# First pass of a transformer layer issued tile by tile, and softmax division moved to GpSimd

### What does this kernel compute?

```python
def attn(h, ...):                      # h: layer-normed x, [2, 8192, 2048]
    q = h @ wq_comp @ wq_up            # 2048 -> 512 -> 16 heads x 128
    q = rmsnorm(partial_rope(q), q_norm_w)
    k = rmsnorm(partial_rope(h @ wk), k_norm_w)    # one head
    v = h @ wv
    mask = (diff >= 0) & (diff < 512)
    scores = where(mask, einsum('bhtd,bsd->bhts', q, k) / sqrt(128), -1e30)
    probs = softmax(concat([scores, sink], -1), -1)
    a = einsum('bhts,bsd->bhtd', probs[..., :t], v)
    return einsum('btgi,gio->btgo', a, out_w1) @ out_w2

def ffn(x, w1, w2, w3):                # weights to -1, 0, 1 by mean |w|
    return bitlinear(sigmoid(bitlinear(x, w1)) * bitlinear(x, w2), w3)

x = x + attn(layernorm(x)); x = x + ffn(layernorm(x))
```

### Which lines change?

The first pass is one loop over tiles in all engines: each turn transposes tile t+1, multiplies tile t by wk, wv and wq_comp side by side in one packed weight (the normalised tile is the stationary operand, so the 512 wide query part is transposed afterwards), and handles the queries of tile t-8. The weights come in four parts. The tile's scale is issued ahead of the next tile's moments, and two buffers hold the query squares. 20 whole chunks are summed here. In attention the magnitude pieces are 64, one in every second pair, GpSimd does the division in place and writes the sink column, and its loads of out_w stand between these.

```diff
-G1, G2, G3 = 16, 36, 36
+G1, G2, G3 = 20, 32, 36
 GCOL1, GCOL = 2 * NW - G1, G1 + 2 * G2 + G3
...
+LEAD = 4
+QSTEP = 4 + LEAD
...
-    for u in range(2, 11):
+    for u in range(2, NSRC):
         hidden_in(u)
-    weight_in(0)
-    weight_in(1)
-    for j in range(NT):
-        if j + 11 < NSRC:
-            hidden_in(j + 11)
-        if j + 2 < G1:
-            weight_in(j + 2)
+        if u >= 7:
+            weight_in(u - 7)
+    for n in range(NSRC - 7, G1):
+        weight_in(n)
...
-    for k in range(3, 32):
-        e.wait_ge(K.s_wo, 4 * (k - 2))
-        if k == 11:
-            left(2)
-        if k == 19:
-            left(3)
-        right(k)
+    e.wait_ge(K.s_neg, 1)
+    for m in range(NPAIR + 1):
+        if m < NPAIR:
+            for q in (2 * m, 2 * m + 1):
+                if q >= 3:
+                    e.wait_ge(K.s_exp, q - 2)
+                e.tensor_copy(out=K.f32(O_SC + q % 3 * 1284 + 1280, 1),
+                              in_=K.sinkb[:, q % 16:q % 16 + 1]
+                              ).then_inc(K.s_snk, 1)
+        if m:
+            pr = (m - 1) % 2 * 2
+            e.wait_ge(K.s_rl, m)
+            for a in range(2):
+                pv = K.bf(O_P + (2 * m - 2 + a) % 6 * 642, 640)
+                e.tensor_scalar(out=pv, in0=pv,
+                                scalar1=K.rl[:, pr + a:pr + a + 1],
+                                scalar2=None, op0=ALU.mult
+                                ).then_inc(K.s_nm, 1)
+        if m >= 4 and m % 4 == 0 and m // 4 + 2 < 32:
+            k = m // 4 + 2
+            e.wait_ge(K.s_wo, m)
+            if k == 11:
+                left(2)
+            if k == 19:
+                left(3)
+            right(k)
...
+    def product_in(u):
+
+        e.wait_ge(K.s_ptev, PTI["x", u, 1] + 1)
+        if u:
+            e.wait_ge(K.s_kvev, u)
+        for kc in range(NKC):
+            if u == 0 and kc % 4 == 0:
+                e.wait_ge(K.d_w[kc // 4], 16)
+            x = K.bf(O_LNT + u % 2 * 2048 + kc * 128, 128)
+            if u >= 4:
+                e.matmul(K.bank(2), x, K.bf(O_W + kc * 768, 512),
+                         start=(kc == 0), stop=(kc == NKC - 1))
+            m = e.matmul(K.bank(3, 0, 256), x,
+                         K.bf(O_W + kc * 768 + 512, 256),
+                         start=(kc == 0), stop=(kc == NKC - 1))
+        m.then_inc(K.s_kv, 1)
...
-    for u in range(4):
-        x_transposes(u)
-    block(0)
-    for u in range(4, 8):
-        x_transposes(u)
-        if u == 5:
-            k_transposes(0)
-    block(1)
-    for j in range(NT):
-        queries(j, 0)
-        queries(j, 1)
-        if j:
-            q_transposes(j - 1)
-        if j % 4 == 0:
-            k_transposes(j // 4 + 1)
-        if j + 8 < NSRC:
-            x_transposes(j + 8)
-        if j % 4 == 3 and j < NT - 1:
-            block(j // 4 + 2)
-    q_transposes(NT - 1)
+    for t in range(-1, NT + QSTEP):
+        j = t - QSTEP
+        if t + 1 < NSRC:
+            x_transposes(t + 1)
+        if 0 <= t < NSRC:
+            product_in(t)
+        for hf in range(2):
+            if 0 <= j:
+                q_transposes(j, hf)
+            if 0 <= j + 1 < NT:
+                queries(j + 1, hf)
+        if 4 <= t < NSRC:
+            c_transposes(t)
+        if t >= 5 and t % 4 == 1 and (t - 5) // 4 < NCH:
+            k_transposes((t - 5) // 4)
...
+    def c_evict(u):
+        n = PTI["c", u, 0]
+        e.wait_ge(K.s_pt, n + 1)
+        if u >= 10:
+            e.wait_ge(K.s_q, 2 * (u - 9))
+        e.activation(out=K.bf(O_Q1T + u % 6 * 512, 512),
+                     in_=K.bank16(n % 2)[:, 0:512], func=AF.Copy
+                     ).then_inc(K.s_ptev, 1)
...
+    def product_evict(u):
+
+        b, c = u // 4, u // 4 % 2 * 4 + u % 4
+        e.wait_ge(K.s_kv, u + 1)
+        if u >= 4:
+            if u >= 6:
+                e.wait_ge(K.s_pt, PTI["c", u - 2, 0] + 1)
+            e.activation(out=K.bf(O_Q1 + u % 2 * 512, 512), in_=K.bank(2),
+                         func=AF.Copy).then_inc(K.s_c1, 1)
+        e.activation(out=K.bf(O_V + u * 128, 128),
+                     in_=K.bank(3, 128, 128), func=AF.Copy)
+        if b >= 2:
+            e.wait_ge(K.s_kn, b - 1)
+        e.activation(out=K.f32(O_KRAW + c * 256, 128),
+                     in_=K.bank(3, 0, 128), func=AF.Copy)
+        if u:
+            e.wait_ge(K.s_kvev, u)
+        e.activation(out=K.f32(O_KSQ, 128), in_=K.bank(3, 0, 128),
+                     func=AF.Square, accum_out=K.krs[:, c:c + 1]
                      ).then_inc(K.s_kvev, 1)
...
-        if n:
-            e.wait_ge(K.s_red, n)
-        e.activation(out=K.f32(O_SQ, 1024)
+        if n >= 2:
+            e.wait_ge(K.s_red, n - 1)
+        e.activation(out=K.f32(O_SQ + hf * 2048, 1024)
...
+    for t in range(-1, NT + QSTEP):
+        j = t - QSTEP
+        if t + 1 < NSRC:
+            x_evict(t + 1)
+        if 0 <= j:
+            q_squares(j, 0)
+            q_squares(j, 1)
+        if 0 <= t < NSRC:
+            product_evict(t)
+        if t + 3 < NSRC:
+            normalise(t + 3)
+        if 0 <= j:
+            q_evict(j)
+        if 4 <= t < NSRC:
+            c_evict(t)
+        if t >= 4 and t % 4 == 0 and t // 4 <= NCH:
+            k_deviation(t // 4 - 1)
+        if t >= 5 and t % 4 == 1 and (t - 5) // 4 < NCH:
+            k_evict((t - 5) // 4)
+        if t + 4 < NSRC:
+            x_deviation(t + 4)
...
-        if m < NPAIR and m * 9 // 16 != (m + 1) * 9 // 16:
-            n = m * 9 // 16
+        if m % 2 == 0 and m // 2 < 2 * G2:
+            n = m // 2
...
-    for u in range(6):
-        x_moments(u + 1)
-        x_scale(u)
-    k_rope(0)
-    k_sums(0)
-    k_scale(0)
-    for u in range(6, 10):
-        x_moments(u + 1)
-        x_scale(u)
-    k_rope(1)
-    for j in range(NT):
-        if j % 4 == 0:
-            k_sums(j // 4 + 1)
-        q_rope(j, 0)
-        if j % 4 == 0:
-            k_scale(j // 4 + 1)
-        q_rope(j, 1)
-        q_sums(j, 0)
-        q_sums(j, 1)
-        if j + 10 < NSRC:
-            x_scale(j + 10)
-            if j + 11 < NSRC:
-                x_moments(j + 11)
-        magnitude(j)
-        if j % 4 == 3 and j < NT - 1:
-            k_rope(j // 4 + 2)
+    x_moments(1)
+    x_scale(0)
+    x_moments(2)
+    x_scale(1)
+    for t in range(-1, NT + QSTEP):
+        j = t - QSTEP
+        if 0 <= j:
+            q_rope(j, 0)
+        if t + 3 < NSRC:
+            x_scale(t + 3)
+        if 0 <= j:
+            q_rope(j, 1)
+            q_sums(j, 0)
+            q_sums(j, 1)
+        if t + 4 < NSRC:
+            x_moments(t + 4)
+        if t >= 4 and t % 4 == 0 and t // 4 <= NCH:
+            k_rope(t // 4 - 1)
+            k_scale(t // 4 - 1)
+        if 0 <= t - 4 < G1:
+            magnitude(t - 4)
...
-        e.tensor_copy(out=K.f32(sc + 1280, 1), in_=K.sinkb[:, hh:hh + 1])
...
-    def normalised(m):
+    def inverse(m):
         e.wait_ge(K.s_exp, 2 * m + 2)
         pr = m % 2 * 2
         if m >= 2:
             e.wait_ge(K.s_nm, 2 * m - 2)
-        step(e.reciprocal(out=K.rl[:, pr:pr + 2], in_=K.lsum[:, pr:pr + 2]))
-        settle()
-        for a in range(2):
-            pv = K.bf(O_P + (2 * m + a) % 6 * 642, 640)
-            e.tensor_scalar(out=pv, in0=pv, scalar1=K.rl[:, pr + a:pr + a + 1],
-                            scalar2=None, op0=ALU.mult).then_inc(K.s_nm, 1)
+        e.reciprocal(out=K.rl[:, pr:pr + 2], in_=K.lsum[:, pr:pr + 2]
+                     ).then_inc(K.s_rl, 1)
...
-            normalised(m - 1)
+            inverse(m - 1)
```

More of the change, by code:

```diff
@@ L31 @@
 O_KT, O_V = 99780, 102340
[L33 to L36, removed]
+O_H, O_LNB, O_LNT, O_Q1, O_Q1T = 32768, 40960, 45056, 49152, 50176
+O_ROT, O_QR, O_SQ, O_KRAW = (53248, 55296), 57344, 59392, 63488
+O_W, O_WQU, O_TAB, O_GP1 = 65536, 77824, 86016, 88576
+O_KROT, O_KN, O_KSQ = 96768, 97792, 98304
 O_OW1 = (65536, 57344)
@@ L49 @@
 CT = 36
-G1, G2, G3 = 16, 36, 36
+G1, G2, G3 = 20, 32, 36
 GCOL1, GCOL = 2 * NW - G1, G1 + 2 * G2 + G3
+LEAD = 4
+QSTEP = 4 + LEAD
 def pt_units():
     order = []
-    for u in range(4):
-        order += [("x", u, 0), ("x", u, 1)]
-    for u in range(4, 8):
-        order += [("x", u, 0), ("x", u, 1)]
-        if u == 5:
-            order.append(("k", 0, 0))
-    for j in range(NT):
-        if j:
-            order += [("q", j - 1, 0), ("q", j - 1, 1)]
-        if j % 4 == 0:
-            order.append(("k", j // 4 + 1, 0))
-        if j + 8 < NSRC:
-            order += [("x", j + 8, 0), ("x", j + 8, 1)]
-    order += [("q", NT - 1, 0), ("q", NT - 1, 1)]
+    for t in range(-1, NT + QSTEP):
+        if t + 1 < NSRC:
+            order += [("x", t + 1, 0), ("x", t + 1, 1)]
+        if 0 <= t - QSTEP < NT:
+            order += [("q", t - QSTEP, 0), ("q", t - QSTEP, 1)]
+        if 4 <= t < NSRC:
+            order.append(("c", t, 0))
+        if t >= 5 and t % 4 == 1 and (t - 5) // 4 < NCH:
+            order.append(("k", (t - 5) // 4, 0))
```

(178 more changed lines are left out.)

8 lines of the change are left out of this document (1 added, 7 removed).

### What does the profiler show before the change?

The page is one execution under the profiler, slowest core; times in us unless marked ns, Lnnn a source line. Parts: engine busy times, 40 slices in busy tenths (PEclk is TensorE's granted clock), DMA queues, the critical chain, the costliest instruction groups (busy, mean ns, idle before and its releaser), DMA issues.

```text
span 3175.8 us, 42658 instructions; the slowest of 8 cores (3155.7 to 3175.8 us)
## 1 busy us (share of the span) xinstructions
PE 2758.3 (87%) x15684; PEld 1477.1 (47%) x15960; DVE 1352.4 (43%) x2370; ACT 916.7 (29%) x1446; POOL 66.7 (2%) x108
## 2 busy tenths in 40 slices
PE   0466658787788998899999999999999899989999
PEld 0344436565677444444444444444444344434444
DVE  1355457676778333433333334444444350051000
ACT  1345447676777455312221221000000000000000
POOL 0011110000000000000000000000000000000000
PEclk9888879898999999999999999999999999999999
DMA  6322165656554788545544543344334274474442
GB/s 141 120 107 107 54 140 142 135 127 138 136 122 112 252 306 298 208 166 179 179 177 166 178 153 110 126 139 139 136 126 139 90 256 146 137 247 140 131 128 85
DMA packets 107212, 485.60 MB, mean 153 GB/s; under 512 B 10096, under 2 KB 33280, under 8 KB 73344
## 3 DMA queue, kind: packets, MB, share of 16 engines
q1 hardware_dynamic: 65904, 332.88, 31.2%
q10 hardware_dynamic: 35456, 102.77, 9.2%
q0 software_dynamic: 5648, 47.20, 8.4%
HBM read 473.38 MB, written 56.62 MB: 167 GB/s over the span
## 4 chain that ended last, share of the span: by engine, by line
PE 69%; DMA 14%; DVE 6%; issue 5%; ACT 5%; ACTq 0%; DVEq 0%; SPq 0%
PE PS L674 38%; PE PS L686 17%; DMA arena<-ffn_w 10%; DMA arena<-h 3%; PE PS L573 3%; PE PS L635 2%; PE PS L498 2%; PE PS L586 2%; PE PS L598 2%; PE PS L516 1%; DVE bst L1019 1%; PE PS L491 1%; ACT arena L919 1%; ACT arena L896 1%; DVE arena L1188 1%
## 5 line engine op out<-in xcount | busy, mean ns | idle before, releaser
L674 PE MATMUL PS<-arena 128*128 128x512 bf16 x5519 | 1211.1, 379 | 10.9 <-DVE arena L1284 5.0
L674 PEld LDWEIGHTS PS<-arena 128*128 128x128 bf16 x5632 | 551.3, 98 | 670.0 <-issue 6.8
L686 PE MATMUL PS<-arena 128*128 128x512 bf16 x2760 | 610.2, 381 | 33.9 <-DVE arena L1344 20.3
L686 PEld LDWEIGHTS PS<-arena 128*128 128x128 bf16 x2816 | 276.1, 98 | 368.0 <-issue 38.6
L1321 DVE TENSOR_TENSOR arena<-arena,PS 128x1024 bf16<-128x1024 f32 x88 | 107.5, 1222 | 714.1 <-PE PS L674 714.1
L953 ACT ACTIVATE arena<-PS 128x1024 f32<-128x1024 f32 x88 | 90.1, 1024 | 1028.4 <-PE PS L674 1028.4
L1284 DVE SCALAR_TENSOR_TENSOR arena<-arena,thr 128x2048 bf16<-128x2048 f32 (+1 forms) x154 | 315.3, 2047 | 16.4 <-DVE arena L1280 0.5
L573 PE MATMUL PS<-arena 128*128 128x256 bf16 x2048 | 253.0, 278 | 0.2 <-issue 0.2
L1188 DVE CUSTOM_DVE_ANT_0 arena<-PS,arena,sinkb 128x640 f32<-128x640 f32 x256 | 238.7, 937 | 0.3 <-issue 0.3
L860 ACT ACTIVATE arena<-arena,negm 128x641 bf16<-128x641 f32 x256 | 211.6, 830 | 56.1 <-DVE negm L1188 55.3
L573 PEld LDWEIGHTS PS<-arena 128*128 128x128 bf16 x2048 | 205.0, 100 | 42.3 <-issue 3.5
(11 more groups left out here) (96 smaller groups left out, 1760.5 us busy)
## 6 DMA issues: line engine op xcount, KB each, us to landing
arena<-ffn_w SPq DMA_DIRECT2D x206, 1024.0 KB, 6.3
arena<-ffn_w SPq DMA_DIRECT2D x116, 512.0 KB, 5.4
arena<-hid_mid ACTq DMA_DIRECT2D x32, 1408.0 KB, 7.3
arena<-h SPq DMA_DIRECT2D x36, 1024.0 KB, 7.1
arena<-out_w POOLq DMA_DIRECT2D x32, 1024.0 KB, 9.8
hid_mid<-arena ACTq DMA_DIRECT2D x88, 256.0 KB, 4.1
x_mid<-arena ACTq DMA_DIRECT2D x16, 1024.0 KB, 6.9
arena<-x_mid SPq DMA_DIRECT2D x32, 512.0 KB, 6.1
```

Of the source, the lines that this page charges most:

```text
L674: m = e.matmul(K.PS[:, pc:pc + 512], K.bf(wq + kc * 128, 128), K.bf(F_LN2T + kc * RT + hf * 1024 + nn * 512, 512), start=(kc == 0), stop=( ...
L686: return e.matmul(K.PS[:, i * 512:(i + 1) * 512], K.bf(F_LN2T + c // 11 * F_PIECE + c % 11 * 512 + i // 2 * 128, 128), K.bf(w3_slot(g // 4 ...
```

### What were the times without the change?

| | us |
|---|---|
| three runs: median (lowest to highest) | 3182.95 (3181.95 to 3238.64) |
| the profiled execution: time, span of its slowest core | 3177.33, 3175.8 |
| busy in the span: TensorE, VectorE, ScalarE, GpSimd | 2758.3, 1352.4, 916.7, 66.7 |
| one division, VectorE (L1204, 128x640 bf16) | 0.384 |
| one copy of the sink column, VectorE (L1187, 128x1) | 0.148 |
| one rotation step, GpSimd (L414, 128x256 of f32, two inputs) | 0.728 |
| one magnitude piece, ScalarE (L896, 128x1024 f32) | 1.049 |
| a 512 KB weight piece in attention, issue to landing (median) | 5.6 |
| a 1024 KB load of out_w in attention, issue to landing (median) | 9.7 |

### What did the forecast say?

The prediction took both stages, first pass and attention, to be bound by waits rather than by a full engine. It summed 3183 - 100 (first pass) - 45 (attention) to about 3035 us, range 2965 to 3105.

### Faster or slower?

Change in run time: -4.5%.

The changed kernel takes 3041.51 us (median; 3183.39 us before, in runs beside it). Over the runs compared the ratio is 0.9546, 95% interval 0.9527 to 0.9566: 4.5% faster. In some executions one die shows a lower granted clock and the time is some per cent longer; these are left out of the ratios, so the experiments are given as ratios to the kernel before and by their profiled execution.

The account below looks back on a forecast made before the run.

Parts of the forecast that it names:

- Start of the first pass: First pass, start: with the scale ahead of the next moments, a tile takes some 7 us, not 10.6; about 35 us less.
- Tile by tile: First pass, 150 to 440 us: mixing products and queries could raise TensorE to about 0.85; 65 us counted.
- Late weight pieces: Attention: waits of the 16 of 72 pieces in adjacent pairs go, the others stay late beside out_w loads; 45 us less.
- The division on GpSimd: Attention: taking division from VectorE frees 0.77 us a pair, but TensorE then bounds the pair, so it brings little.
- The other side, 3190 us: Attention: divisions of 1.8 us or more plus waits make a pair 5.3 us; attention grows 100 us; chance of slower 0.02.

### Why the sum came out right while both its stages missed

**The measured outcome in one sentence.** The change is 138 us faster in the profiled execution because the first pass is 126 us shorter (first scores at 316.7 us, 442.5 before; 312.1 with the attention of before put back behind the new first pass), while attention, 18 us shorter, lost most of what its spaced weight pieces won to GpSimd's slow division; with the division alone back on VectorE the kernel's span was 2956.5 us instead of 3037.6.

**The sum, by luck.** The forecast took 100 us from the first pass and 45 from attention; 126 and 18 were measured, and 6 us were lost behind them. That 145 stands beside 138 is two errors that cancel: 26 us too little in one stage, 27 too much in the other.

**Start of the first pass: forecast 35 us, measured 36.8.** The forecast read a chain of load, moments, normalising for one tile after the other, 10.6 us each, blamed the scale that VectorE issued behind the next tile's moments, and expected some 7 us a tile. After the change two tiles took 13.2 to 15.3 us. With that order alone put back in the changed kernel, the chain returned at 10.6 to 12.0 us a tile, and the first query product moved from 129.0 to 153.2 us. So 24 of the 37 us are shown to be this. Of the other 13, about 7 lie ahead of the fourth tile already (its moments came at 61.5 us in that run, at 68.4 before), in the wait for data that the forecast had let stand; the rest was not taken apart.

**Tile by tile: forecast 65 us, measured 89.** The forecast said that blocks of four tiles make engines take turns and that mixing would raise TensorE to about 0.85 busy. It came to 0.83 (155.9 of 188.0 us), and from the first query product to the first scores TensorE's idle time fell from 95 us (276.5 less 181.4) to 32 (188.0 less 155.9). The order of scale and moments matters here as well, which the forecast had confined to the start: with it undone this stretch took 212.3 us instead of 187.7, so 25 of the 89 us are the order's and 64 the rest of the new loop. That the 64 come from the mixing is argued and not shown, since no run undid it alone. TensorE's waits for ScalarE to copy out the transposed queries fell from 72.5 us to 8.0 in the stretch, and VectorE's for a query product from 79.9 to 2.4. But ScalarE itself had waited 29.6 us for the one buffer of the query squares, and the change also adds a second: a rival for part of the 64 us that stands untested. TensorE's matmul time fell too, by 26 us, as its mean granted clock in the stretch rose from 0.81 to 0.96 of the upper of its two levels; the forecast took it as fixed. The products that fall into the stretch are not quite the same, so that is an observation, not a split.

**Attention, in four runs.** All behind the new first pass, median of the eight cores (lowest to highest), us:

| | division and sink column on VectorE | both on GpSimd |
|---|---|---|
| 72 pieces in 9 of 16 pairs | 615.1 (606.8 to 634.1) | 634.1 (626.8 to 638.8) |
| 64 pieces, one in every second pair | 508.3 (501.6 to 511.8) | 579.6 (572.4 to 582.1) |

**Late weight pieces: forecast 45 us, worth 107 beside the division on VectorE, 55 beside GpSimd's.** The forecast let the waits of the 16 pieces in adjacent pairs go and the others stay. That much held: in the kernel before all 16 were late, 58.1 us, and 20 of the other 56, 44.0 us; with 64 spaced pieces and the division on VectorE 16 pieces were late, 37.0 us. What failed is the size: ScalarE's waits fell by 92 us on the slowest cores (129.2 to 37.0) and the stage by 122 (634.1 to 511.8), so the stage lost more than the waits themselves. Why is not shown. That there are eight pieces fewer may be part of it, 8.4 us of ScalarE's time at 1.05 us each; the runs did not part their number from their spacing.

**The division on GpSimd: forecast to bring little, cost about 70 us.** The step that failed is that TensorE would set the pace; the forecast kept GpSimd for its other side, if a division cost 1.8 us. It cost 1.88. That price was in the table of times before: GpSimd's rotation step takes 0.728 us for 256 columns, 2.84 ns a column, and the division 1.876 for 640, 2.93 ns a column. One input instead of two and bf16 input instead of f32 bought nothing per column, and the forecast should have taken the one price it had as the likely case. Two divisions, two copies: where GpSimd is busy without a gap a pair takes 3.96 us; with the division on VectorE, at 0.385 us each, a pair takes 3.48 where nothing is late. 0.48 us over 128 pairs is 61 of the 69 us (581.0 less 511.8) by which attention is shorter with the division and the sink column back on VectorE.

The Trainium skill, GPSIMD Engine Reference, section Engine selection, calls GpSimd about half as fast as VectorE for operations with two inputs and roughly at line rate with one. The trace does not agree for this form: with one tensor input it took 1.876 us against VectorE's 0.385.

**The tempting reading that fell.** After the change the longest wait of the exponentials, 113.5 us over attention, is for the sink column that GpSimd writes behind a division. With that copy moved to VectorE and the division left, attention fell only from 572 to 582 us to 565 to 571. With the division moved and the copy left, it fell to 506 to 511. The wait is where the slow division shows, not what costs the time: once it is gone, the exponentials wait 97.9 us for the row minimum of the masking instead, for which they had waited 5.1, and the stage is hardly shorter.

**The other side, 3190 us,** supposed waits beside 1.8 us divisions and 5.3 us a pair. The divisions were as long, but a pair took 4.32 us in the mean: with pieces that seldom came late GpSimd was kept fed, 527.6 of 581 us. With 72 pieces put back it stood 60.4 us waiting for the sums, and yet its work cost only 19 us there (615.1 to 634.1) instead of 71 (508.3 to 579.6). The two costs don't add; each hides a part of the other.

**Inside attention the same luck.** On the slowest cores 64 spaced pieces took the stage from 599 to 512 us and GpSimd's work took it back to 581, where 45 and nothing had been forecast; 18 came out. The split depends on the order: had the division moved first, it would have seemed to cost little and the spacing to bring 55.

**Open.** The attention of the old form took 607 to 634 us behind the new first pass and 591 to 601 behind the old one, its pieces 129.2 instead of 102.1 us late on the slowest cores. Why was not settled.

### What carries over to other kernels?

Before work is moved to an idle engine, price it per column by the nearest operation that this engine already does in the trace, sum it over one turn of the pipeline, and compare it with the turn of the engine that sets the pace: an engine that was 2% busy became the bottleneck at 3.96 us a turn. Where one buffer is reloaded beside a pipeline, space its uses by more than a load; the average rate says nothing of two uses in adjacent turns. When a total comes out as forecast, still check each stage: here a change that looked like one success held a part that cost 2%. Where two edits meet in one stage, measure all four combinations: the price of one was 71 us or 19, by the state of the other.

### What was not expected of the hardware?

In the two forms measured, GpSimd's price per column was nearly the same: 2.84 ns for two f32 inputs over 256 columns, 2.93 for one bf16 input written in place over 640. A part of it is fixed, since the copy of a single column took 0.181 us. And the price was steady: 256 divisions lay between 1.874 and 1.892 us while VectorE masked beside them, whose operation took 0.944 us (0.935 in the kernel before). The Trainium skill, SBUF — State Buffer, section Who interferes with whom, has the SBUF ports that VectorE and GpSimd share as the only place where engines contend, by a lock that blocks one of them for a whole instruction, and says that a VectorE instruction with at most one SBUF input, outside its two-port modes, does not contend. The trace agrees: the masking reads its scores from PSUM and only the mask as a whole tensor from SBUF, and no delay of a division's length shows in it (0.939 to 0.947 us).
